# Two tables of eight sequences each instead of twelve and four, and a resident copy of the sequences that the last sums read

## The diff under test

The boundary between the tables moves from sequence 12 to 8; the tiles become 23 and 23, 46 as before. The first table's counts, load and lists stand among the work of sequences 13 and 14, and the first six gathers ahead of and among the work of sequence 15. The transposes of tile 0 follow those of sequence 15's router directly. `x2` gets a place for each sequence in SBUF, the last sums read it there, and eight of the sixteen sums still stand behind the last tile.

```diff
-GROUPS = ((0, 12), (12, B))
+GROUPS = ((0, 8), (8, B))
-        x2 = sb("x2", [128, D])
+        x2 = sb("x2", [128, B, D])
...
 def load_row(i):
-                sp.dma_start(xrow[:, k, :], x2_hbm[i]).then_inc(c_x[k], 16)
...
 def xat_norm(i):                                   # DVE
-                freed(dve, d_x2, i, 16, 16)
-                freed(dve, r_T, i, 1, 1)
...
 def row_add(i):
-                ...scalar_tensor_tensor(xrow[:, k, :], yrow[:, k, 0, :], pr[:, i, 0:1], xrow[:, k, :], ALU.mult, ALU.add)
+                ...scalar_tensor_tensor(yrow[:, k, 0, :], yrow[:, k, 0, :], pr[:, i, 0:1], x2[:, i, :], ALU.mult, ALU.add)
...
 # SP
+            load_table(0)
             load_pad(14)
...
-            load_table(0)
...
 # PE
             xat_probs_T(13, 6)
+            token_ids(0)
...
             route_T(15)
+            tile_T(0)
             route_logits(15)
-            route_count(15)
-            token_ids(0)
-            tile_T(0)
             tile_T(1)
...
+            token_ids(1)                # behind tile_project(8); before, behind tile_hidden_T(20)
...
 # DVE
             xat_max(13, 6)
+            tables(0)
+            route_top(12)
             xat_max(13, 7)
...
+            table_take(0)
...
             xat_mask(15)
+            token_ids_take(0)
...
             tile_hidden_low(4)
+            table_take(1)               # before, behind tile_hidden_low(13)
...
             tile_hidden_low(26)
+            row_add(0)                  # before, behind tile_hidden_low(34)
...
 # POOL
+            tile_gather(0)
             xat_less_max(14, 7)
+            tile_gather(1)
+            tile_gather(2)
+            tile_gather(3)
+            tile_gather(4)
             xat_less_max(15, 0)
...
+            tile_gather(5)
...
             route_scatter(15, 1)
+            tile_scatter(0)
+            route_scatter(15, 0)        # before, behind tile_scatter(8)
```

More of the change, by code:

```diff
@@ L479, in store_x2 @@
                 have(sp, w_x2, i, 1, 1)
[L480 removed]
+                freed(sp, d_x2, i, 16, 16)
+                sp.dma_start(x2_hbm[i], x2[:, i, :]).then_inc(d_x2, 16)
             def step(j):
@@ L548, in _ @@
             store_row(4)
+            store_row(5)
+            store_row(6)
+            store_row(7)
             load_row(8)
-            store_row(5)
+            load_row(11)
+            load_row(10)
             load_row(9)
[L552 to L555, removed]
             load_row(12)
@@ L773, in route_T @@
                 for k in range(KT_D):
-                    last = pe.transpose(mb[:, k * 128:(k + 1) * 128], x2[:, k * 128:(k + 1) * 128], ident[:])
+                    last = pe.transpose(mb[:, k * 128:(k + 1) * 128], x2[:, i, k * 128:(k + 1) * 128], ident[:])
                 last.then_inc(r_T, 1)
@@ L965, in _ @@
             xat_out_T(13)
+            xat_probs_T(14, 2)
+            xat_scores(14, 5)
+            xat_project(13)
             xat_values(14, 1)
-            xat_probs_T(14, 2)
-            xat_project(13)
             xat_values(14, 2)
-            xat_scores(14, 5)
+            xat_scores(14, 6)
             xat_x_T(15)
@@ L973, in _ @@
             xat_qkv(15)
-            xat_scores(14, 6)
+            xat_probs_T(14, 4)
+            xat_scores(14, 7)
             xat_values(14, 3)
-            xat_probs_T(14, 4)
             route_T(13)
-            xat_scores(14, 7)
+            xat_probs_T(14, 5)
             xat_values(14, 4)
             route_logits(13)
-            xat_probs_T(14, 5)
+            xat_values(14, 5)
             xat_keys_T(15)
-            xat_values(14, 5)
             xat_queries_T(15, 0)
@@ L1006, in _ @@
             xat_probs_T(15, 3)
+            xat_values(15, 1)
             xat_values(15, 2)
             xat_values(15, 3)
+            xat_scores(15, 7)
             xat_probs_T(15, 4)
-            xat_scores(15, 7)
             route_T(14)
             xat_probs_T(15, 5)
+            route_logits(14)
             xat_values(15, 4)
-            route_logits(14)
+            xat_probs_T(15, 6)
             xat_values(15, 5)
-            xat_probs_T(15, 6)
             xat_probs_T(15, 7)
@@ L1030, in _ @@
             tile_T(2)
+            route_count(15)
             tile_hidden(1)
@@ L1067, in _ @@
             tile_T(12)
+            tile_project(8)
             tile_hidden_T(9)
-            tile_project(8)
+            token_ids(1)
+            tile_T(13)
             tile_hidden(11)
-            tile_T(13)
             tile_hidden_T(10)
             tile_project(9)
+            tile_T(14)
             tile_hidden(12)
-            tile_T(14)
             tile_hidden_T(11)
@@ L1194, in _ @@
             tile_project(39)
+            tile_hidden(42)
             tile_T(44)
-            tile_hidden(42)
+            tile_hidden_T(41)
             tile_project(40)
-            tile_hidden_T(41)
             tile_hidden(43)
             tile_T(45)
+            tile_hidden_T(42)
             tile_project(41)
-            tile_hidden_T(42)
             tile_hidden(44)
+            tile_hidden_T(43)
             tile_project(42)
-            tile_hidden_T(43)
             tile_hidden(45)
@@ L1436, in _ @@
             mla_probs_take(15, 3)
+            wpj_split(0)
             mla_out_take(15, 2)
-            wpj_split(0)
             wpj_split(1)
+            xat_probs_take(13, 5)
+            wpj_split(2)
             mla_out_take(15, 3)
             xat_exp(13, 6)
-            xat_probs_take(13, 5)
-            xat_exp(13, 7)
-            wpj_split(2)
             wpj_split(3)
@@ L1449, in _ @@
             wpj_split(7)
+            xat_exp(13, 7)
             xat_queries_take(14, 0)
@@ L1465, in _ @@
             xat_probs_take(14, 3)
+            xat_exp(14, 5)
+            xat_probs_take(14, 4)
             xat_arrange_hi(15)
-            xat_probs_take(14, 4)
             route_take(13)
-            xat_exp(14, 5)
             xat_probs_take(14, 5)
+            xat_exp(14, 6)
             route_cast(13)
-            xat_exp(14, 6)
             xat_exp(14, 7)
@@ L1500, in _ @@
             route_take(15)
+            tile_take(0)
+            tile_take(1)
             route_cast(15)
@@ L1510, in _ @@
             tile_take(3)
+            route_slots_cast(15)
             tile_hidden_take(0)
@@ L1545, in _ @@
             tile_take(12)
+            tile_out(8)
             tile_hidden_take(9)
-            tile_out(8)
+            tile_take(13)
             tile_relu(11)
-            tile_take(13)
             tile_hidden_take(10)
@@ L1631, in _ @@
             tile_out(29)
+            row_norm(0)
             tile_relu(32)
+            tile_hidden_take(31)
             tile_take(34)
-            tile_hidden_take(31)
             tile_out(30)
+            row_norm(1)
             tile_relu(33)
@@ L1662, in _ @@
             tile_hidden_take(38)
+            row_norm(2)
             tile_out(37)
-            row_norm(0)
+            row_norm(3)
+            tile_relu(40)
             tile_take(42)
             tile_hidden_take(39)
-            tile_relu(40)
             tile_out(38)
-            row_norm(1)
-            row_norm(2)
-            row_norm(3)
+            tile_relu(41)
             tile_take(43)
-            tile_relu(41)
             tile_hidden_take(40)
             tile_out(39)
+            row_norm(4)
+            tile_relu(42)
+            tile_hidden_take(41)
             tile_take(44)
-            tile_relu(42)
             tile_out(40)
-            tile_hidden_take(41)
+            row_norm(5)
             tile_relu(43)
             tile_take(45)
+            tile_hidden_take(42)
             tile_out(41)
-            tile_hidden_take(42)
-            row_norm(4)
-            row_norm(5)
             tile_relu(44)
+            tile_hidden_take(43)
             tile_out(42)
-            tile_hidden_take(43)
             tile_relu(45)
             tile_hidden_take(44)
+            row_norm(6)
             tile_out(43)
+            row_norm(7)
             tile_hidden_take(45)
             tile_out(44)
-            row_norm(6)
-            row_norm(7)
             tile_out(45)
@@ L2118, in _ @@
             xat_max(14, 3)
+            mla_norm(15)
             xat_out_norm(13)
-            mla_norm(15)
             xat_max(14, 4)
-            wpj_split(7)
+            xat_max(14, 5)
             xat_norm_stats(13)
-            xat_max(14, 5)
+            xat_max(14, 6)
             xat_norm(13)
             xat_bias(15)
-            xat_max(14, 6)
             xat_max(14, 7)
+            xat_mask(15)
+            token_ids_take(0)
             route_top(13)
-            xat_mask(15)
+            wpj_split(5)
             xat_keys(15, 0)
+            xat_keys(15, 1)
             route_hot(13)
-            xat_keys(15, 1)
+            wpj_split(7)
             xat_max(15, 0)
@@ L2150, in _ @@
             xat_norm(15)
+            tile_low(0)
             route_top(15)
@@ L2153, in _ @@
             gaps(1)
```

(141 more changed lines are left out.)

93 lines of the change are left out of this document (35 added, 58 removed).

## What the kernel has to compute

```python
x = _layernorm(x + _L0_attn_ref(x, ...))                    # latent attention, 16 heads
x = _layernorm(x + _L0_xattn_ref(x, ctx_2048, masks, ...))  # cross attention, 32 heads
x = _layernorm(x + _L0_ffn_ref(x, w_router, w_fc, w_proj))
# _L0_ffn_ref, per token:
router_logits = x_flat @ w_router
top_vals, top_idx = jax.lax.top_k(router_logits, 2)
probs = jax.nn.softmax(top_vals, axis=-1)
h = jnp.square(jax.nn.relu(jnp.einsum('nc,ecd->ned', x_flat, w_fc)))
y = jnp.einsum('ned,edc->nec', h, w_proj)
out = jnp.einsum('nec,ne->nc', y, w_tok)     # w_tok holds probs at the two experts
```

## The kernel as it stood

| | before |
|---|---|
| measured, median of 3 (lowest to highest) | 821.3 us (818.21 to 822.62) |
| the profiled execution: time, span | 817.27 us, 815.4 us |
| PE busy / DVE / ACT / POOL, share of the span | 83% / 70% / 59% / 61% |
| chain that ended last, largest shares | PE 63%, DMA 11%, DVE 8%, POOL 6% |
| gather of one tile, POOL L2463 | 46 times, 967 ns each |
| load of one sequence's results, Px<-y_hbm | 16 times, 256 KB, 4.0 us to landing |

### Its profile

One profiled execution on the slowest core, in us unless ns is written; L12 is line 12 of the kernel. 1 busy time (PEld: TensorE's weight loads), 2 busy tenths in 40 slices (PEclk: granted clock), 3 DMA queues, 4 the chain that ended last, 5 costly groups with the idle time before them and its releaser, 6 DMA issues.

```text
span 815.4 us, 16365 instructions
## 1 busy us (share of the span) xinstructions
PE 674.9 (83%) x5110; PEld 550.4 (68%) x5110; DVE 570.7 (70%) x1413; ACT 481.3 (59%) x1446; POOL 497.2 (61%) x656
## 2 busy tenths in 40 slices
PE   2727789999999989999999999999977269798650
PEld 2615567777888868878888778888654158777540
DVE  1413558888988879989899888898976525353673
ACT  0402556776777758777778677776856026455441
POOL 0012455776766857768677676786886347777641
PEclk9956999999999999999999999999989569899795
DMA  8430000000000100001000000000000133333564
GB/s 303 160 154 1 14 21 10 13 7 29 21 8 22 26 9 23 7 21 29 7 22 16 21 21 9 21 23 8 15 11 8 20 58 105 107 105 112 184 202 129
DMA packets 35858, 42.48 MB, mean 52 GB/s; under 512 B 8128, under 2 KB 31936, under 8 KB 35136
## 3 DMA queue, kind: packets, MB, share of 16 engines
q1 hardware_dynamic: 30336, 29.37, 11.7%
q0 software_dynamic: 5440, 12.08, 5.5%
HBM read 31.06 MB, written 10.37 MB: 51 GB/s over the span
## 4 chain that ended last, share of the span: by engine, by line
PE 63%; DMA 11%; DVE 8%; POOL 6%; issue 5%; ACT 4%; SPq 1%; ACTq 0%; POOLq 0%; DVEq 0%
PE ob L608 11%; PE qb L608 8%; PE sa L648 6%; PE sx L732 5%; PE sa L608 5%; PE ob L669 4%; PE xo L742 4%; PE sx L722 4%; PE mb L608 3%; DMA pad<-in_padmask 3%; PE qb L637 3%; PE sa L655 3%; PE mb L710 2%; DMA Px<-y_hbm 2%; DMA xT<-in_xT 1%
## 5 line engine op out<-in xcount | busy, mean ns | idle before, releaser
L2395 POOL TENSOR_TENSOR Px<-Px,mxx 128x512 f32<-128x512 f32 x128 | 135.2, 1057 | 92.5 <-DVE mxx L1867 91.6
L1260 ACT ACTIVATE Pa<-Pa,nmx 128x128 f32<-128x128 f32 x256 | 99.5, 400 | 5.0 <-DVE nmx L1809 5.0
L1864 DVE TENSOR_TENSOR Px<-sx,comb 128x512 f32<-128x512 f32 x128 | 87.1, 681 | 5.7 <-PE sx L722 3.2
L1867 DVE TENSOR_REDUCE mxx<-Px 128x4 f32<-128x512 f32 x128 | 87.8, 686 | 4.4
L1307 ACT ACTIVATE PTx<-sx 128x512 f32<-128x512 f32 x128 | 76.4, 597 | 15.9 <-PE sx L732 13.3
L1299 ACT ACTIVATE Px<-Px 128x512 f32<-128x512 f32 x128 | 80.1, 628 | 6.5 <-POOL Px L2395 6.3
L732 PE MATMUL sx<-ident,Px 128*128 128x128 f32 x512 | 79.0, 278 | 2.5 <-ACT Px L1299 1.5
L2389 POOL TENSOR_TENSOR Pa<-Pa,rec 128x512 f32<-128x512 f32 x64 | 66.5, 1040 | 19.6 <-DVE rec L1813 19.6
L648 PEld LDWEIGHTS sa<-KT,QT 128*128 128x128 f32 x512 | 67.4, 196 | 8.3 <-DVE QT L1801 5.3
L648 PE MATMUL sa<-KT,QT 128*128 128x128 f32 x512 | 69.8, 280 | 3.7 <-DVE QT L1801 3.6
L2384 POOL TENSOR_TENSOR Qs<-rcos,rsin 128x256 f32<-128x256 f32 x64 | 46.6, 728 | 40.8 <-DVE rcos L1792 40.4
(11 more groups left out here) (245 smaller groups left out, 1924.1 us busy)
## 6 DMA issues: line engine op xcount, KB each, us to landing
Px<-y_hbm SPq DMA_DIRECT2D x16, 256.0 KB, 4.0
stage<-in_wqnT SPq DMA_DIRECT2D x1, 2048.0 KB, 11.5
stage<-in_wo SPq DMA_DIRECT2D x1, 2048.0 KB, 13.1
stage<-in_wfc SPq DMA_DIRECT2D x1, 2048.0 KB, 7.4
stage<-in_wpj SPq DMA_DIRECT2D x1, 2048.0 KB, 12.0
xT<-in_xT SPq DMA_DIRECT2D x16, 128.0 KB, 4.2
x_res<-in_x SPq DMA_DIRECT2D x16, 128.0 KB, 2.0
ctxT<-in_ctxT SPq DMA_DIRECT2D x16, 128.0 KB, 4.5
```

The costliest lines, as they stand in the source:

```text
L1260: act.activation(head, head, ACT.Exp, bias=nmx[:, n % 2, j:j + 1], accum_out=sums[:, n % 2, j:j + 1]).then_inc(a_ex, 1)
L1864: dve.tensor_tensor(masked, sx[0][:].rearrange("p (h s) -> p h s", h=HC), comb[:].unsqueeze(1).to_broadcast([128, HC, 128]), ALU.add).then ...
L1867: dve.tensor_reduce(mxx[:, n, :], masked, AX.X, ALU.max).then_inc(w_mx, 1)
L2395: gp.tensor_tensor(scores, scores, mxx[:, n, :].unsqueeze(2).to_broadcast([128, HC, 128]), ALU.subtract)\
```

## Expected

It took latency alone to set the end between attention and the tiles. Its terms, -20.6 + 3 - 2 - 3 + 2.5 = -20 us, gave about 802 us, with 790 to 812 us in 8 of 10 cases.

## Measured

| | before | after |
|---|---|---|
| measured, median (lowest to highest) | 821.4 us (818.2 to 822.6) | 828.5 us (827.9 to 829.1) |
| span of the profiled execution | 815.4 us | 826.1 us |
| granted clock of TensorE, mean | 0.925 | 0.919 |
| moved by DMA | 42.48 MB | 40.39 MB |
| load of one sequence's results to landing | 4.0 us | 3.6 us |

A forecast was written before the change was run, and what follows sets the result against it.

The forecast's parts named there:

- The saving: Between the last router transposes (637.2 us) and tile 0 (657.8): earlier lists and first gathers take 20.6 us off the chain.
- The charge of 3 us for the early work: End of attention: about 4 us of VectorE table work and six GpSimd gathers of 0.97 us move in; 3 of 10 charged.
- The second table: Among the tiles: the last sequence's scatter comes earlier, but so does the take waiting for it; a stall stays, 2 us gained.
- The tail: Behind the last tile: all eight rows now need the last scatter, 1 us issue and 2.4 landing, partly hidden before; 2.5 lost.
- The sums: First sums, which waited 5.0 us for their load: spread over more tiles, half of a row's loads go; 3 us gained.
- The strongest way to the other side: All 10 us of early work on the chain; second table, first sums and tail stalls each grow about 5 us: 826 us.

## Afterwards

### Why the prediction was wrong

The prediction said 802 us (790 to 812); 828.5 us were measured, 0.95% slower than before. Its sum was 20.6 us saved ahead of tile 0, 3 charged for the work moved into attention, 2 and 3 gained at the second table and at the first sums, 2.5 lost in the tail; this makes 801 us, and 802 was written.

**The main cause.** The wait ahead of tile 0 did go (21.3 us from the last router transposes to the first tile's before, 0.5 after), but three other stretches gave back more than these 20.8 us: attention ended 16.7 us later, the second table's stall among the tiles was 6.3 us longer (with the rest of that stretch 7.4), and the tail behind the last tile 7.4 us longer. Two of the three were isolated: with four of the last eight sums freed from the second table's last scatter, the kernel took 822.1 us beside 822.4 of the kernel before (ratio 0.9994); with four of the table's scatters cut from 128 numbers to 16, the ratio was 0.9983. Either one alone brings the loss to nothing, within the noise. And the early start was worth little: with all of its work put back behind attention the kernel took 831.9 us, 3.4 more than the change, which is not clear of noise (ratios 1.0126 and 1.0095, with intervals that overlap).

**The saving: right in mechanism, wrong in what was waited for.** The 10.4 us of the first gather were read as latency that an earlier list would hide. They were in part a queue. Before, the last table's six scatters, issued from 626.5 to 646.1 us, landed 8.5 to 22.3 us after their issue, the last of them 11.5 after; this row of the view of transfers (of the issue at 646.15; name, queue, kind, count, median us to landing) says so:
```profile
ids_hbm<-tok,slotu POOLq DMA_INDIRECT x1, 11.5
```
646.15 + 11.5 = 657.65, and the gather issued behind it at 647.41 landed at 657.8. A gather issued at 660.49, with no table scatter ahead of it, landed after 2.7 us:
```profile
xg<-x_hbm,src POOLq DMA_INDIRECT x1, 2.7
```
So of the 20.6 us some 10.4 - 2.7 = 7.7 (an estimate) were the queue's drain, not the list's lateness. The change still removed the wait, since its first gathers stand ahead of those scatters; but the second table then met the drain. That the saving came out to 0.2 us is in part luck.

**The charge of 3 us for the early work: the term that failed most.** It was worked out from GpSimd's idle 7 of 20 us, as if idle time were room. Attention ended 16.7 us later: 3.4 by the load of the mask of sequence 13, and 13.3 between that mask and the last transposes (99.0 us after 85.7). With the early work put back behind attention this distance was 91.5 us: so the work that was charged with 3 us cost 7.5 (by one execution each), and the other 5.8 were there without it. What makes these 5.8 was not isolated; the change also reorders other entries of attention in the engines' lists, which no run put back, and this is the nearest candidate.

Of the 7.5, about 3 are the table work: from the first masked scores of sequence 13 to the seventh of sequence 14 it took 50.0 us, and 47.0 with the early work put back (47.4 before). Its first operation took 6.64 us in the place of 0.29, until GpSimd paused, and that GpSimd's pause sets its length was shown by moving the pause: 4.20 us. But waits further on in the lists absorbed some of it, and part of it was paid in the kernel before as well, where the mask of sequence 14 was held in the same way, 3.27 us for 0.29. The gathers with the stall beside them (ScalarE 5.8 us, VectorE 4.1) cost about 5.7: from there to the last masked scores of sequence 15 it took 28.8 us, and 23.1 with the early work put back. (Ahead of both, 1.2 us were gained.) Idle time in these ordered lists was mostly waits of the list; an operation put into it pushed what follows, and where VectorE and GpSimd excluded each other, also the other engine.

**The second table: sign wrong.** Said: the scatter comes earlier, 2 us gained. The stall grew from 7.45 to 13.8 us between two tiles. One scatter takes GpSimd's queue for about (657.65 - 626.5) / 6 = 5.2 us, by the six before (an average: single landings came 2.4 to 7.1 us behind the one before). Before, the last sequence's two scatters were issued 23 us apart among the tiles (669.89 and 692.98), and the last landed after 6.1 us; after, the last four were issued within 7 us (662.99 to 669.63), behind four others from 642.03 on, and the last landed after 12.66. The prediction took the 6.1 us for the scatter's latency, which would stay the same wherever it is issued. With four of the scatters cut to 16 numbers the last landed after 3.26 us and the tiles were 2.9 us apart there, in the same place and order. Taking up the table later in VectorE's list brought nothing clear of noise (829.7 us): the long gap broke up into three of 5.7, 4.4 and 3.1 us, as the tiles' own scatters stand in the same queue.

**The tail: right in mechanism, size off.** Said 2.5 us, measured 7.4 (28.1 to 35.5). The prediction saw that all eight rows would wait for the last scatter and took the issue and landing as partly hidden before. But before, two of the eight rows were added ahead of the last matmul, as they belonged to the first table; after, the first is added 6 us behind it. With four rows freed the tail was 25.9 us.

**The sums: gain not seen.** Said 3 us gained. From tile 0 to the last matmul it took 7.4 us more, of which the second table makes 6.3; so the rest, with the sums, lost about 1. The loads did get shorter (4.0 to 3.6 us, 2.1 MB less moved), but of the loads on the chain only that of the first sums shows it: 3.8 us instead of 5.0, with the tiles 8.9 us apart there instead of 10.3.

**The strongest way to the other side** that the prediction named, 826 us by all early work on the chain and three stalls grown by 5 us each, came near in time, in part by luck: attention cost 16.7 us and not 10, and the first sums' wait didn't grow. Slower by over 0.5% was given a chance of 0.04.

What stays open, beside the 5.8 us above: why the mask's load of sequence 13 landed in 8.4 us instead of 4.6, and what made the stall at the gathers. The late mask was there in all seven kernels with tables of eight (waits of 2.2 to 3.9 us, none before). Its load is issued 1.6 us behind the second of the two scatters of sequence 8, the first sequence of the second table, and that scatter's last update came 8.6 us after its issue, 5.2 in the kernel before, where this sequence goes into the first table. The first table shows the same in the kernel before: the second scatter of sequence 0 landed after 8.9 us, and the mask's load behind it after 8.0 (its neighbours 3.6 and 4.4). So slow scatters at the start of a table and a late load go together; why they are slow was not isolated. As for the stall, ScalarE and VectorE waited for TensorE: the updates of four groups of its matmuls, whose ends the trace puts at 622.3 to 623.9 us, all came between 626.85 and 627.04. Whether TensorE itself stood or only its signals isn't shown. Freeing the sums and shortening the scatters together wasn't tried; if the two add, the estimate is 1.0095 - 0.0101 - 0.0112 = 0.988 of the time before.

### What to carry to other kernels

When work is moved forward to hide a latency, first ask what it is that is waited for: a list that is late can be hidden, a queue that is still draining can't, and the landings of the transfers ahead in the same queue tell the two apart. Idle time in an engine's ordered list is no room until it is known which wait makes it. A slow operation behind a change isn't all new cost before the same stretch of the kernel before has been searched for the same wait. And a boundary moved to balance one end of a pipeline moves the other end too: count how many of the last results then depend on the last tile. Write down for every stretch between two events what it is before and will be after; here the saving was exact to 0.2 us, and attention, the second table and the tail were off by 14, 8 and 5.

### What the runs showed of the hardware that was not expected

- An indirect scatter of 128 numbers of four bytes holds GpSimd's queue for about 5 us (5.2 on average for six in the kernel before; with 16 numbers each in the last four, the last landed 3.26 us after issue), while the scatter of a tile landed in 2.41 us. Tile gathers and scatters stand behind it: a gather landed after 10.4 us behind six of them and after 2.7 with none ahead.
- A small operation of VectorE (0.29 us) took 6.64 and 4.20 us, each time until GpSimd made a pause; it wasn't let in between GpSimd's operations that follow each other directly. A mask operation (0.29 us in the median) took 3.27 in the kernel before and 5.01 with the early work put back.
- ScalarE and VectorE stood for 3 to 6 us together at the burst of gathers in the change and in three of the six other kernels; in the change they waited for TensorE, the updates of whose matmuls came 3.1 to 4.6 us behind the ends that the trace gives. With the gathers moved, ScalarE stood for 11.4 us, later; the profile names no releaser.
